# Spreading the decays of a scan: TensorE transposes replaced by a store and a broadcast load

### What does this kernel compute?

```python
dt = softplus(dt + dt_bias); A = -exp(A_log)
decay = exp(dt * A); dtx = dt[..., None] * xh
def step(h, inp):
    dec_t, dtx_t, B_t, C_t = inp
    h = dec_t[:, :, None, None] * h + dtx_t[..., None] * B_t[:, None, None, :]
    y_t = einsum('bhpn,bn->bhp', h, C_t)
    return (h, y_t)
y = scan(step) + D_skip * xh
y = y * silu(z); y = y * rsqrt(mean(y * y) + EPS) * norm_w
out = y @ out_proj_w
```

### Which lines change?

The decays of all four chunks and heads (16 columns of 124) are transposed once, copied to SBUF as rows, once with the first decay of each row set to zero and once to be turned into running products by one scan of 16 rows. Eight plain rows and four running products per sequence are stored to DRAM and loaded back with a broadcast to 124 partitions, in place into DB. One scan of eight rows gives the two diagonal blocks; the off-diagonal block is the scores times the last decay of the source row times the running product. dt and the decays' power move ahead in the orders of VectorE and GpSimd; some buffers are shared (Tg into Yg, Sq into XT), and a few other steps change places. The first expert weights' loads wait for the row sums in place of the gate.

```diff
+    dec_rows_of = nc.dram_tensor("dec_rows_of", (2, 2, 12, CH), fp32, kind="Internal").ap()
...
+                def decays_out(b):
+                    sp.wait_ge(S.cum_ready, b + 1)
...
+                    for n in range(2):
+                        sp.dma_start(dec_rows_of[b % 2, n, 0:8, :], dec_st[b % 2][8 * n:8 * n + 8, 0, :])\
+                            .then_inc(S.dec_stored, 16)
+                        sp.dma_start(dec_rows_of[b % 2, n, 8:12, :], dec_st[b % 2][8 * n + 4:8 * n + 8, 1, :])\
+                            .then_inc(S.dec_stored, 16)
+
+                def decays_in(b):
+                    sp.wait_ge(S.dec_stored, 64 * (b + 1))
+                    for n in range(2):
+                        later(sp, S.m_ready, 2 * (b - 1) + n + 1)
+                        sp.dma_start(DB[n].rearrange("p r t -> p (r t)"),
+                                     rows(dec_rows_of[b % 2, n].rearrange("r t -> (r t)"), CH)
+                                     .rearrange("p o t -> p (o t)"))\
+                            .then_inc(db_here[n], 16)
+
+                for t in range(UNITS + 1):
+                    if t + 2 < UNITS: load(t + 2)
+                    if t >= 1: decays_out(t - 1); decays_in(t - 1)
...
-                sp.wait_ge(S.yg_ready, 2 * UNITS)
+                sp.wait_ge(S.pr_ready, UNITS)
...
-                def decays(c, n):
...
+                def dec_rows(b, a):
+                    pe.wait_ge(S.dec_ready, b + 1)
+                    if a is not None:
+                        pe.wait_ge(S.tanh_done, a + 1)
+                    nc.tensor.transpose(psum[0:16, 1, 0:CH], dec[b % 2].rearrange("p j h -> p (j h)"),
+                                        ident[0:CH, 0:CH]).then_inc(S.dect_psum, 1)
...
-                    if c is not None: decays(c, 0); scores(c, 0)
                     if b is not None: dt_projection(b, t); bc_projection(b)
+                    if c is not None: scores(c, 0)
...
-                    if c is not None: scores(c, 1); decays(c, 1)
+                    if c is not None: scores(c, 1)
...
-                    if b is not None: projection(b, 1, None); projection(b, 2, None); x_rows(b)
+                    if b is not None: projection(b, 1, None); dec_rows(b, a); projection(b, 2, None); x_rows(b)
...
+                    if a is not None: hn_transposes(a, d, t)
                     if c is not None: output(c)
-                    if a is not None: hn_transposes(a, d, t)
...
+                def dec_copy(b):
+                    act.wait_ge(S.dect_psum, b + 1)
+                    later(act, S.dec_stored, 64 * (b - 1))
+                    nc.scalar.activation(dec_st[b % 2][:, 1, :], psum[0:16, 1, 0:CH], ACT.Copy)
+                    nc.scalar.activation(dec_st[b % 2][:, 0, 1:], psum[0:16, 1, 1:CH], ACT.Copy)\
+                        .then_inc(S.dect_copied, 1)
...
-                    if v is not None and v < UNITS - 5: scatter(v, (2, 3))
+                    if v is not None and v < UNITS - 5: scatter(v, (2,))
+                    if b is not None: decay_of(b)
                     if a is not None: add_bias(a)
                     if c is not None: gate(c, 0)
-                    if b is not None: decay_of(b)
+                    if v is not None and v < UNITS - 5: scatter(v, (3,))
...
-                def long_scans(c, n):
-                def short_scans(c, n):
...
+                def scans(c, n):
+                    dve.wait_ge(db_here[n], 16 * (c + 1))
+                    o = DB[n][:, 0:8, :].rearrange("p r t -> p (r t)")
+                    V.tensor_tensor_scan(o, o, diag8.rearrange("p r t -> p (r t)"), 0.0, ALU.mult, ALU.add)\
+                        .then_inc(S.scan_done, 1)
...
-                    V.tensor_tensor(M0, L0, psum[0:CH, 4, 0:L].unsqueeze(1).broadcast_to([CH, NH, L]),
-                                    ALU.mult)
-                    V.tensor_tensor(M1, L1, psum[0:CH, 4, L:L + CH].unsqueeze(1)
-                                    .broadcast_to([CH, NH, CH]), ALU.mult).then_inc(S.m_ready, 1)
+                    G = psum[0:CH, 4, 0:3 * CH].rearrange("p (k t) -> p k t", t=CH)
+                    V.tensor_tensor(M[:, 0:3:2, :, :], DB[n][:, 0:8, :].rearrange("p (k h) t -> p k h t", h=NH),
+                                    G[:, 0:3:2, :].unsqueeze(2).broadcast_to([CH, 2, NH, CH]), ALU.mult)
+                    for h in range(NH):
+                        last = V.scalar_tensor_tensor(M[:, 1, h, :], G[:, 1, :], DB[n][:, h, CH - 1:CH],
+                                                      DB[n][:, 8 + h, :], ALU.mult, ALU.mult)
+                    last.then_inc(S.m_ready, 1)
+
+                def cum_decays(b):
+                    dve.wait_ge(S.dect_copied, b + 1)
+                    v = dec_st[b % 2][:, 1, :]
+                    V.tensor_tensor_scan(v, v, ones_col[64:80, :].to_broadcast([16, CH]), 1.0, ALU.mult, ALU.mult)\
+                        .then_inc(S.cum_ready, 1)
...
-                    if c is not None: long_scans(c, 0)
                     if b is not None: dt_first(b)
                     if a: x_rest(a)
-                    if c is not None: short_scans(c, 0); decayed_scores(c, 0)
+                    if c is not None: scans(c, 0)
+                    if c is not None: decayed_scores(c, 0)
                     if t == COUNT_AT + 1: full_blocks()
+                    if b is not None: dt_rest(b)
                     if b is not None: bc_taps(b)
-                    if b is not None: dt_rest(b)
-                    if c is not None: skip_add(c, 0); long_scans(c, 1); short_scans(c, 1); decayed_scores(c, 1)
+                    if c is not None: scans(c, 1); skip_add(c, 0); decayed_scores(c, 1)
...
                     if d is not None: logits(d)
+                    if b is not None: cum_decays(b)
...
+                    if a is not None: hn_rest(a)
                     for n in chosen(t): choose(n, ("second",))
-                    if a is not None: hn_rest(a)
```

More of the change, by code:

```diff
@@ L148, in audio_tower @@
         eps_row = sb("eps_row", [128, 4])
-        keep = sb("keep", [CH, 4 * NH])
         wait_carrier = sb("wait_carrier", [1, 1])
@@ L269, in audio_tower @@
         pos[0] = 0
-        diag2 = take(CH, 2, L)
         w_out = take(128, 2, F)
@@ L291, in audio_tower @@
         pos[0] = persist_end
[L292 to L296, removed]
+        DB = [take(CH, 12, CH) for _ in range(2)]
+        M = take(CH, 3, NH, CH)
         Yg = take(128, 2, UT)
-        Sq = take(128, 2, UT)
+        diag8 = take(CH, 8, CH)
         Xd = take(CH, 4, DI)
@@ L318, in audio_tower @@
         dA = nab
-        ee2 = take(CH, 16)
+        pos[0] += 16
         free_at_gate = pos[0]
         Z, XT, BT, CT = [None] * 2, [None] * 2, [None] * 2, [None] * 2
+        dec_st = [None] * 2
         for q in (1, 0):
@@ L325, in audio_tower @@
             XT[q] = take(128, 2, UT)
+            dec_st[q] = arena[64:80, pos[0]:pos[0] + 2 * CH].rearrange("p (k t) -> p k t", t=CH)
             BT[q] = take(64, UT)
@@ L424, in audio_tower @@
         zeros_ready = sem("zeros_ready")
-        pool_step = sem("pool_step")
-        dve_step = sem("dve_step")
         pool_turns = sem("pool_turns")
@@ L442, in audio_tower @@
         hi_ready = sem("hi_ready")
-        a_ready = sem("a_ready")
         splits = [(tokw, [v[:, :, :] for v in tokw2]), (w_in, [v[:, :] for v in w_in2]), (w_tap, [v[:, :, :] for v in w_tap2])]
@@ L459, in audio_tower @@
                  "stats_ready rstd_ready hn_ready hnT_psum hnT_ready pd_ready dtu_ready ip_ready ip_used "
-                 "bc_psum bc_begun bc_used bct_ready nab_ready exp_ready dt_ready dec_ready px_ready xd_ready g_ready pb_ready scan_done "
+                 "bc_psum bc_begun bc_used bct_ready nab_ready exp_ready dt_ready dec_ready px_ready xd_ready g_ready dect_psum dect_copied cum_ready dec_stored db_here0 db_here1 scan_done "
                  "m_ready y_psum t_ready yg_ready sq_ready sq_summed po_ready pr_ready ms_ready rr_ready "
@@ L469, in audio_tower @@
         x_in = (S.x_in0, S.x_in1)
+        db_here = (S.db_here0, S.db_here1)
         scattered = [sem(f"scattered{q}") for q in range(NXS)]
@@ L500, in audio_tower @@
         y_stored = [sem(f"y_stored{q}") for q in range(8)]
-        names = ("y0 y1 mixed ve_ready pow_done rs_ready fh_ready fhT_psum fh_hi fhT_ready "
-                 "up_psum up_used down_psum rest_ready out_ready st0 st1 dve_own pool_own w_parts bias_parts")
+        names = ("y0 y1 mixed ve_ready rs_ready fh_ready fhT_psum fh_hi fhT_ready "
+                 "up_psum up_used down_psum rest_ready out_ready st0 st1 w_parts bias_parts")
         D = namedtuple("D", names)(*[sem("d_" + n) for n in names.split()])
@@ L552, in _ @@
                         .then_inc(S.spare_filled, 16)
-                for u in range(2, UNITS):
-                    load(u)
+                def decays_out(b):
+                    sp.wait_ge(S.cum_ready, b + 1)
+                    for n in range(2):
```

(81 more changed lines are left out.)

### Where does the old version spend its time?

How to read it: one execution, slowest core, us unless ns; L and a number is a source line. 1 busy time by engine, 2 the same in 40 slices (tenths; PEclk the granted TensorE clock), 3 DMA queues, 4 the chain that set the end, 5 groups by cost and what they waited for, 6 DMA issues and landing times.

```text
span 1028.3 us, 22359 instructions
## 1 busy us (share of the span) xinstructions
PE 908.7 (88%) x6324; PEld 794.1 (77%) x6325; DVE 726.5 (71%) x2092; ACT 501.8 (49%) x1259; POOL 588.1 (57%) x649
## 2 busy tenths in 40 slices
PE   3698999999999999999874469999999998669998
PEld 2577878878877877877753359999999998658887
DVE  6356798898898888889865235555565555499993
ACT  3332555555555555555331224555555555555653
POOL 5435454777777777777745644444455544355551
PEclk8687999999999999999777568999999999879999
DMA  7300000100010100000075312332222221224332
GB/s 182 86 11 1 11 11 11 32 24 29 17 29 28 32 28 24 21 16 17 21 213 160 97 34 61 84 83 70 64 66 58 61 67 55 59 80 110 99 101 51
DMA packets 72057, 59.12 MB, mean 57 GB/s; under 512 B 19169, under 2 KB 61468, under 8 KB 71985
## 3 DMA queue, kind: packets, MB, share of 16 engines
q1 hardware_dynamic: 63440, 41.88, 15.7%
q0 software_dynamic: 8544, 16.34, 4.8%
HBM read 35.62 MB, written 23.81 MB: 58 GB/s over the span
## 4 chain that ended last, share of the span: by engine, by line
PE 49%; DVE 24%; issue 15%; POOL 8%; another core or an unknown queue 1%; DMA 1%; ACT 1%; SPq 0%; DVEq 0%; POOLq 0%; ACTq 0%
PE psum L967 13%; PE psum L952 13%; DVE arena L1504 4%; DVE arena L1852 4%; PE psum L650 4%; PE psum L651 3%; POOL x_slots L1362 3%; PE psum L652 3%; PE psum L785 2%; PE psum L802 2%; DVE arena L1857 2%; DVE h_all L1552 2%; PE psum L961 2%; DVE arena L1512 2%; POOL arena L1338 2%
## 5 line engine op out<-in xcount | busy, mean ns | idle before, releaser
L1189 ACT ACTIVATE arena<-psum,arena 128x128 f32<-128x128 f32 x556 | 158.9, 368 | 152.9 <-PE psum L952 131.5
L1395 POOL DMA_INDIRECT y_tokens<-arena x139 | 137.7, 990 | 156.8 <-DVE arena L1802 105.7
L952 PE MATMUL psum<-arena 128*128 128x128 f32 x1112 | 152.8, 282 | 24.7 <-DVE arena L1795 14.0
L952 PEld LDWEIGHTS psum<-arena 128*128 128x128 f32 x1112 | 139.2, 197 | 26.3 <-DVE arena L1789 13.6
L967 PE MATMUL psum<-arena 128*128 x1112 | 156.1, 283 | 0.4 <-issue 0.4
L1362 POOL DMA_INDIRECT x_slots<-arena,idx x128 | 127.8, 999 | 34.5 <-issue 34.5
L967 PEld LDWEIGHTS psum<-arena 128*128 128x128 f32 x1112 | 137.6, 194 | 7.2 <-issue 1.0
L1789 DVE COPY arena<-arena 128x644 f32 x139 | 76.8, 552 | 72.8 <-issue 66.2
L1795 DVE TENSOR_SCALAR arena<-psum,lng,lnb 128x128 f32<-128x128 f32 x139 | 56.9, 409 | 49.9 <-PE psum L961 38.7
L1504 DVE TENSOR_TENSOR_SCAN arena<-psum,arena 124x496 f32<-124x496 f32 x64 | 72.5, 1175 | 12.8 <-PE psum L785 9.6
L1332 POOL TENSOR_TENSOR arena<-arena 128x496 f32<-128x496 f32 x32 | 40.0, 1250 | 38.4 <-DVE arena L1532 38.4
(11 more groups left out here) (283 smaller groups left out, 2215.1 us busy)
## 6 DMA issues: line engine op xcount, KB each, us to landing
arena<-x_slots SPq DMA_DIRECT2D x139, 64.5 KB
arena<-y_tokens SPq DMA_DIRECT2D x16, 448.0 KB
arena<-in_x SPq DMA_DIRECT2D x16, 256.0 KB, 3.0
out_tokens<-arena SPq DMA_DIRECT2D x16, 224.0 KB
y_tokens<-arena POOLq DMA_INDIRECT x139
x_slots<-zero_src SPq DMA_DIRECT2D x33, 64.5 KB, 3.5
moe_all<-in_x SPq DMA_DIRECT2D x4, 512.0 KB, 6.0
x_slots<-arena,idx POOLq DMA_INDIRECT x128
```

Source lines behind the costliest of these rows:

```text
L952: last = nc.tensor.matmul(psum[:, 2 + b.q % 2, k * 128:(k + 1) * 128], w1_blk[b.q % 4][:, k * 128:(k + 1) * 128], hT[b.q % 2], start=True, ...
L1189: last = nc.scalar.activation(EHT[t.q % 2][:, k * 128:(k + 1) * 128], psum[:, 2 + t.q % 2, k * 128:(k + 1) * 128], ACT.Silu, bias=w1_blk[t ...
L1395: nc.gpsimd.indirect_dma_start(out=y_tokens, out_offset=bass.IndirectOffsetOnAxis(ap=xb[t.q][:, F:F + 1].bitcast(i32), axis=0), in_=YO[t.q ...
```

### What were the times without the change?

| | |
|---|---|
| median of 3 runs | 1022.83 us (1019.97 to 1023.35) |
| profiled execution | 1030.06 us, its span 1028.3 us |
| busy share of the span: PE, DVE, ACT, POOL | 88%, 71%, 49%, 57% |
| unit loop | about 60 to 540 us of the span |
| expert blocks and last stage | about 540 to 1028 us |
| chain that ended last | PE 49%, DVE 24%, issue 15%, POOL 8% |

### Did it help?

Change in run time: +7.4%.

The kernel after took 1100.08 us (median of 10 runs, 1097.67 to 1103.85), the one before 1023.09 us (10 runs). The ratio is 1.0743, with a 95% interval of 1.0706 to 1.0779: 77 us slower, outside the forecast range of 975 to 1011 us.

The account below looks back on a forecast made before the run. The prediction took TensorE to bound the sixteen-unit loop at 30.0 us a unit. Of net 2.45 us removed per unit it kept 2.0 us after new waits, x 16 = 32 us off 1023.09 us: 991 us, range 975 to 1011.

Parts of the forecast that it names:

- TensorE sets the pace, so 2.45 us less in its order shorten the step: Sixteen-unit loop: TensorE, busy 49.11 of 50 us, bounds it; net 2.45 us less work takes its order towards 27 us a unit.
- Two groups of eight transposes are 2.6 us of TensorE's order: TensorE, each unit: sixteen column transposes removed, two groups of eight at 1.31 us standing on the chain, 2.6 us.
- 2.0 us a unit are kept after new waits: Unit loop: some of the 2.45 us is lost to new waits; 2.0 us x 16 units = 32 us is saved.
- VectorE's durations: VectorE, each unit: double-width scans about 2.2 us each, fused products 0.345 us each, cumulative scan 0.39 us.
- VectorE's saving: VectorE, each unit: net about 1.5 us less work, with scans no longer waiting for TensorE.
- ScalarE and GpSimd have room: Unit loop: GpSimd saves one small product, ScalarE gains two small copies, and both have room by busy time.
- Most broadcast loads land in time: Decays through DRAM: 1.48 MB of broadcast loads per unit, started past mid-step, mostly land before the next step wants them.
- late loads are the strongest way to slower: Decays' two loads take 17 us, come several us late; 3 us waiting per unit, about 1040 us; slower chance 0.10.

### Why the forecast of a faster kernel was wrong

The forecast was 991 us; the kernel took 1100 us. **Main cause:** the change moved VectorE's short-convolution taps 4.2 us later in the step (from 3.64 to 7.85 us behind the residue of x), and ScalarE's copy of the router's input stands behind the silu that needs the taps. TensorE, which needs that copy for the ranks and logits of the experts, waits 3.8 us a step for it (4.06 us in the step at 317 us), and then works at half clock (5.2 us in that step). With ScalarE's copy and tanh put ahead of that silu, and everything else of the change left, the kernel took 1036.8 us, 1.006 of before in place of 1.074. With only the rest of dt (`dt_rest`) put ahead of the taps (`bc_taps`) in the old kernel it took 1056.8 us, 1.027.

- *TensorE sets the pace, so 2.45 us less in its order shorten the step.* This step failed. TensorE was busy 49.11 of 50 us, but part of the work was filling a wait: eight of the sixteen transposes began 0.36 us before the router's copy ended, and the ranks behind them needed that copy. Taking these eight away cannot bring the ranks more than about 0.5 us forward (from 294.85 us to the copy's end at 294.32), even if nothing else moves.
- *Two groups of eight transposes are 2.6 us of TensorE's order.* This term was too large. The 1.31 us of a group is its length on the chain, up to the scan on VectorE that waited for it; TensorE itself went on earlier. Its next instruction began 0.89 us after the start of the one group (293.96 to 294.85 us) and 0.97 us after that of the other (279.22 to 280.19), so both held 1.86 us a unit. With 0.16 us for the transpose that came in, some 1.7 us were removed and not 2.45.
- *2.0 us a unit are kept after new waits.* This step failed in sign. The sum priced the instructions on each engine and not what was pushed later by the new order. Summed over windows of 0.5 us in 11 steps of the loop, TensorE idled 4.4 us a step in place of 0.7. It was also at half clock for part of the work behind its waits, which cost an estimated 3.4 us a step (half of its busy time at a clock of 0.50), and nothing before. Against these 7.1 us stand some 1.9 us less work by the same sums, which leaves the 5.2 us that a step grew by.
- *VectorE's durations.* Right within 0.02 us an instruction: 2.21 us for the double scan, 0.337 for a fused product, 0.41 for the cumulative scan. But VectorE's saving did not reach the step, as the scan and products now stand between the residue of x and the taps, 1.4 us longer than what stood there.
- *ScalarE and GpSimd have room.* They have by busy time; their order is what bound. With the router's copy moved ahead, GpSimd's power of the decays, 2.9 us, which the change put ahead of the bias, held up the relu and with it a silu that TensorE waited for, 1.9 us a step. With that silu put ahead of the relu too, the kernel took 1025.4 us, 0.9999 of before: the waits were pushed from place to place (1.3 us a step now stood ahead of the shared expert's product), and TensorE still idled 1.7 us a step against 0.7 before, so more than half of the work taken from it came back as idle time. No run here had the transposes gone and none of these waits, so what their removal alone is worth is not shown.
- *Most broadcast loads land in time, and late loads are the strongest way to slower.* The first half held: from 110 to 520 us the scan waited 0.0 us for its 720.8 KB. The named way to slower was not the one that came: the whole profile has 10.2 us of such waits, twice at the start of the loop and twice at its end. (Its 1040 us sets 3 us of waiting against 2 us saved; 3 us a unit beyond the saving would have been about 1071.)

The clock was not in the sum at all: in the windows of 50 us from 110 to 460 us it was 1.00 before and 0.83 to 0.93 after, and 0.50 behind that wait of 4.06 us. The Trainium skill, page "TensorE: Matmul & The Clock Gate", part 1, says that "the default state is throttled, and activity releases the throttle". The trace agrees: the granted clock was 0.50 after 4.06 us without a matmul.

Still open is how the loss splits between the rest of dt and the longer scan and products ahead of the taps. The taps put back ahead of dt gave 1062.6 us, 1.032 of before, but the clock moved with the waits, so the halves cannot be read off as a sum.

### What carries over to other kernels?

A busy engine may be filling a wait: before counting removed work as saved, look at the instruction behind it, ask what it waits for, and when that arrives. When a change reorders one engine, follow every consumer of what moved later, through each in-order engine behind it, down to the engine that sets the pace; here two swapped lines on VectorE cost 26 us by themselves, and one line moved behind two others on ScalarE brought the loss from 7.4% down to 0.6%. The length of a group on the chain is not what it holds of its engine's order; that is the start of the next instruction less its own. A wait on TensorE costs more than its length if the clock falls behind it.

### What was not expected of the hardware?

The clock fell behind short waits too. With the taps put back ahead of dt, TensorE waited 0.80 us ahead of the logits at 278 us, and 1.7 us after it resumed the products of 496 columns went from 0.39 to 0.61 us; the clock was 0.50 from 280 to 282 us. In the kernel before, a wait of 0.7 us in each step left the clock at 1.00. With ScalarE's router copy and one silu moved ahead, a wait of 1.3 us a step left it at 1.00 in six of the seven windows of 50 us from 110 to 460 us. So the length of a wait alone does not decide it, and these runs do not show what does.
